# Expert outputs scaled and biased in one VectorE step, with the gated bias made ahead by ScalarE

## The chip, the cores and the metric

The kernel runs on one core of a Trainium2 chip. The metric is the device time of one execution in microseconds (us); the median of several runs is compared. Engine names in the rows: PE is TensorE (matmul), PEld its weight loads, DVE is VectorE, ACT is ScalarE, POOL is GpSimd, SP is SyncE, which here only issues DMAs.

## The reference

A graph attention layer is followed by a layer of eight experts, both with a residual. N is 4096 rows, D is 512.

```python
x = x + gnn(layernorm(x), key, value, adj, ...)      # masked softmax attention, 4096 x 4096
# experts, on h = layernorm(x):
gate = softmax(h @ Wg + bg)                          # 8 experts
topk_vals, topk_idx = top_k(gate, 2)
gate_sparse = einsum('bsk,bske->bse', topk_vals, one_hot(topk_idx, 8))
gate_sparse = gate_sparse / sum(gate_sparse, -1)
y = einsum('bsi,eoi->bseo', h, We) + be              # be: one bias row of 512 per expert
x = x + einsum('bseo,bse->bso', y, gate_sparse)
```

Each row therefore receives two terms of the form gate * (h @ We[e].T + be[e]).

## The kernel before

**Attention.** Up to about 1543 us the kernel folds weights, projects keys and values, and goes over 32 tiles of 128 rows: scores, mask, softmax, product with the values. Its last tiles are routed (normalised, gate logits, top two, ranks within the expert, indirect DMA of each row to a slot of its expert) while the experts already start. Of these late steps the text names the routing exponent `gap_exponent` (ScalarE, L1021), the picks (VectorE, L1364) and the rank product (TensorE, L1756).

**Experts.** Rows are grouped by expert into blocks of 128 slots: 39 blocks for the first half of the rows, 39 for the second, 78 in all, numbered 0 to 77 in the order in which they are processed. That order is fixed: 33 blocks of the first half, 33 of the second, then six pairs. A block is a `Step` with `first` (its number), `h` (its half) and buffer numbers. All engines walk the same list, each in its own queue, and meet at semaphores:

- SP loads the block's rows and its two extra columns, row number and gate (`load_block`, L657 and L658 in the first half, L650 in the second).
- TensorE, for blocks of the second half, transposes the rows two blocks ahead (`turn_block`, L1813), then multiplies with the expert's weights into one of four PSUM banks (`multiply_block`, `product`, L1633 to L1635: 12 matmuls).
- ScalarE, for the second half, copies the upper part of the transposed rows (`block_hi`, L1046).
- VectorE copies row number and gate (`block_lo`, L1570 and L1571), makes the lower part of the transposed rows (L1575), and two blocks later adds the bias (`block_bias`, L1583): PSUM times 1/WS plus `be_all[e]`, into one of two `y_tmp` buffers. WS is 16, by which the weights were scaled up.
- ScalarE multiplies by the gate (`block_gate`, L1053) from `y_tmp` into one of 16 `y_out` buffers.
- GpSimd adds the block to the output rows by an indirect DMA (`add_block`, L827). It waits for `y_scaled`, reads from a table whether this block can share rows with the one or two before it of the same half, and if so waits until they have landed.

The waits between them: TensorE reuses a PSUM bank after `y_biased` of four blocks before; VectorE reuses a `y_tmp` after `y_scaled` of two blocks before; ScalarE reuses a `y_out` after the add of 16 blocks before has landed; VectorE's `block_lo` waits for the same event before it overwrites row number and gate.

ScalarE's queue also issues the weight loads. An expert's weights are two transfers of 512 KB. Experts 0 to 3 (counted from 0) are loaded before the first block, the other four after the gate of the blocks in `WEIGHTS_AT`: 0, 3, 5 and 6. ScalarE has two more routing steps between the gates: `gap_exponent(T - 2)` after block 1 and `gap_exponent(T - 1)` after block 8. VectorE's routing steps lie between its bias steps, among them `route_gates(T - 1)`, with the picks, after block 9.

Of the kernel before, what the change touches and what calls it, by code (L numbers as in the profile page):

```python
# [5 lines left out]
F32 = mybir.dt.float32  # L6
F16 = mybir.dt.float16
U32 = mybir.dt.uint32
ALU = mybir.AluOpType
ACT = mybir.ActivationFunctionType  # L10
AX_X = mybir.AxisListType.X

P = 128
# [3 lines left out]
WS = 16.0  # L17


def graph_attention_moe_kernel(nc, x, adj, keyT, valueT, Wq, bq, Wk, bk, Wv, bv, WmT, bm, Wg, bg, WeT, be, outs):  # L20
# [19 lines left out]
    N, D = x.shape  # L40
    E = WeT.shape[0]
# [14 lines left out]
    SEQ = HALVES * BLOCKS  # L56
    LEAD, PAIRS = 33, 6
    AT_ONCE = 3
    WEIGHTS_AT = (0, 3, 5, 6)
    OF_HALF = [0] * LEAD + [1] * LEAD + [0, 1] * PAIRS  # L60
    AHEAD = 2
    TOKS = 16
    ROW = D + 2
    ROW_AT = D + 8
    RING = 16
    YB = 4
# [17 lines left out]
    with ctx:  # L84
        def sb(name, shape, dt):
            return ctx.enter_context(nc.sbuf_tensor(name, shape, dt))

        def sem(name):
            return ctx.enter_context(nc.semaphore(name))
# [170 lines left out]
        last_tile, first_tile, span = (spans[:, i:i + 1] for i in range(4, 7))  # L260
        tok_ids = sb("tok_ids", [P, TOKS], U32)
        tok_gates = sb("tok_gates", [P, TOKS], F32)
        tok_id = lambda b: tok_ids[:, b:b + 1]
        tok_gate = lambda b: tok_gates[:, b:b + 1]

        ps = ctx.enter_context(nc.psum_tensor("ps", [P, 8, 512], F32))

# [11 lines left out]
        y_bank = lambda b: ps[:, b, :]  # L279
# [121 lines left out]
        tokT_hi = sem("tokT_hi")  # L401
        tokT_lo = sem("tokT_lo")
        y_mm = sem("y_mm")
        y_biased = sem("y_biased")
        y_scaled = sem("y_scaled")
        y_added = [sem(f"y_added{b}") for b in range(RING)]

# [441 lines left out]
        def _(act):  # L849
# [108 lines left out]
            def load_expert(e):  # L958

                act.wait_ge(s_mm, (T - 1) * C + e + 1)  # L960
                for a in range(2):
                    nc.scalar.dma_start(we_parts[:, 2 * e + a], we_dram[2 * e + a]).then_inc(we_loaded[e], 16)
# [77 lines left out]
            def block_hi(st):  # L1040
                if not st.h:
                    return
                act.wait_ge(tokT_mm, st.i1 + 1)
                if st.i1 >= YB:
                    act.wait_ge(y_mm, st.step_of_row(YB) + 1)
                nc.scalar.activation(tokT[:, st.t4, 0], tokT_bank(st.t2).rearrange("p (k n) -> p k n", k=KC),  # L1046
                                     ACT.Copy).then_inc(tokT_hi, 1)

            def block_gate(st):
                act.wait_ge(y_biased, st.count())  # L1050
                if st.has(RING):
                    act.wait_ge(y_added[st.b8], st.added(RING))
                nc.scalar.activation(y_out[:, st.b8, :], y_tmp[:, st.b2, :], ACT.Copy,  # L1053
                                     scale=tok_gate(st.b16)).then_inc(y_scaled, 1)

            for b in range(PTR):
                act.wait_ge(pT_loaded[b], 16 * 2 * T)
            load_expert(3)
            for st in lead[:AHEAD]:
                block_hi(st)  # L1060
            for st in lead:
                block_hi(st.ahead())
                block_gate(st)
                if st.first == 0:
                    split_rows(T - 1)
                if st.first == 1:
                    gap_exponent(T - 2)
                if st.first == 8:
                    gap_exponent(T - 1)
                if st.first in WEIGHTS_AT:  # L1070
                    load_expert(4 + WEIGHTS_AT.index(st.first))
            for st in rest:
                if st.first + AHEAD < SEQ:
                    block_hi(st.ahead())
                block_gate(st)

        @block.vector
        def _(dve):
# [486 lines left out]
            def block_lo(st):  # L1565

                dve.wait_ge(tok_loaded[st.b16], st.loads())
                if st.has(TOKS):
                    dve.wait_ge(y_added[st.b8], st.added(TOKS))
                nc.vector.tensor_copy(tok_id(st.b16), tok_in[st.b16][:, D:D + 1])  # L1570
                nc.vector.tensor_copy(tok_gate(st.b16), tok_in[st.b16][:, D + 1:D + 2]).then_inc(tok_meta, 1)  # L1571
                if not st.h:
                    return
                dve.wait_ge(tokT_hi, st.i1 + 1)
                nc.vector.tensor_tensor(tokT[:, st.t4, 1], tokT_bank(st.t2).rearrange("p (k n) -> p k n", k=KC),  # L1575
                                        tokT[:, st.t4, 0], ALU.subtract).then_inc(tokT_lo, 1)

            def block_bias(st):
                e = dve.value_load(tab_expert[0:1, bass.ds(st.at, 1)], min_val=0, max_val=E - 1)
                dve.wait_ge(y_mm, st.count())  # L1580
                if st.has(2):
                    dve.wait_ge(y_scaled, st.count(2))
                nc.vector.scalar_tensor_tensor(y_tmp[:, st.b2, :], y_bank(st.bank), 1.0 / WS, be_all[:, e, :],  # L1583
                                               ALU.mult, ALU.add).then_inc(y_biased, 1)

            for st in lead[:AHEAD]:
                block_lo(st)
# [3 lines left out]
            for st in lead:  # L1591
                block_lo(st.ahead())
                if st.first == 0:
                    route_rows(T - 1)
                if st.first < E:
                    dve.wait_ge(be_loaded[st.first], BE_LOADED)
                block_bias(st)
                if st.first == 0:
                    route_low(T - 1, 1)
                if st.first == 1:  # L1600
                    route_top2(T - 2)
                if st.first == 2:
                    route_gates(T - 2)
                if st.first == 5:
                    route_slots(T - 2, 1)
                if st.first == 8:
                    route_top2(T - 1)
                if st.first == 9:
                    route_gates(T - 1)
                if st.first == 12:  # L1610
                    route_slots(T - 1, 1)
                    count_blocks(1)
                if st.first == 13:
                    sum_blocks(1)
                if st.first == 14:
                    spread_blocks(1)
                if st.first == 15:
                    mark_blocks(1)
                if st.first == 16:
                    span_blocks(1)  # L1620
# [7 lines left out]
        def _(pe):  # L1628
# [188 lines left out]
            def multiply_block(st):  # L1817
                e = pe.value_load(tab_expert[0:1, bass.ds(st.at, 1)], min_val=0, max_val=E - 1)
                pe.wait_ge(we_ready, e + 1)
                if st.h:  # L1820
                    pe.wait_ge(tokT_lo, st.i1 + 1)
                    rows = tokT[:, st.t4]
                else:
                    pe.wait_ge(tok_loaded[st.b16], st.loads())
                    rows = turned_row(st).rearrange("p (h k) n -> p h k n", h=2)
                if st.has(YB):
                    pe.wait_ge(y_biased, st.count(YB))
                product(y_bank(st.bank), [((rows[:, 0, k, :], rows[:, 1, k, :]),
                                         (we[:, e, k, 0], we[:, e, k, 1])) for k in range(KC)]).then_inc(y_mm, 1)

# [54 lines left out]
```

## Time and profile before

| | us |
|---|---|
| median of three runs | 1777.81 |
| lowest and highest | 1775.58, 1778.45 |
| the profiled execution, its own time | 1774.62 |
| its span, first to last instruction | 1772.9 |
| mean granted TensorE clock | 0.998 of full speed |

The profile is of one execution, and all rows are of it. Durations and starts in the rows are in us unless marked ns, and starts count from the first instruction. "Idle before" is how long the engine stood idle ahead of an instruction and what released it. VectorE and ScalarE can start an instruction shortly before the one ahead of it has ended, so durations of neighbours overlap a little.

### The profile page before, as it was taken

To read this page: it belongs to the slowest core of one execution; us is meant where nothing else is said; L and a number is where in the kernel's file an instruction comes from. 1 tells how busy PE (TensorE), PEld (TensorE's weight loads), DVE (VectorE), ACT (ScalarE), POOL (GpSimd) and SP (SyncE) were. 2 spreads that over 40 slices of the span, in tenths; PEclk is the share of its full clock that TensorE was granted. 3 is DMA by queue.
4 is the path that set the end of the run, shared out by engine and by line. 5 is a ranking of instruction groups with operands and counts; after the bars stand their busy time and mean duration, and the time that the engine had idled before them with its cause. 6 is when DMAs were issued, how large, how long until landed. Compare 5 with 4: busy or idle time off the path is not lost.

```text
span 1772.9 us, 32436 instructions
## 1 busy us (share of the span) xinstructions
PE 1752.0 (99%) x8486; PEld 805.6 (45%) x8486; DVE 1160.7 (65%) x3137; ACT 746.3 (42%) x1438; POOL 254.1 (14%) x285
## 2 busy tenths in 40 slices
PE   8999999999999999999999999999999999999997
PEld 3444444444444444444444444444444444444553
DVE  6988766666666666666666766666666666454443
ACT  4666454444444444444444344433333334323432
POOL 3000000000000000000000000000000000145664
PEclk9999999999999999999999999999999999999999
DMA  8788656767776777677666677788777778899994
GB/s 253 225 234 249 184 134 149 169 158 165 166 168 162 161 164 166 159 160 166 160 154 148 173 177 181 175 182 177 180 172 174 172 178 207 219 299 246 205 160 61
DMA packets 513107, 318.77 MB, mean 180 GB/s; under 512 B 402065, under 2 KB 418449, under 8 KB 513042
## 3 DMA queue, kind: packets, MB, share of 16 engines
q1 hardware_dynamic: 475442, 258.16, 61.6%
q0 software_dynamic: 16864, 34.70, 9.5%
q10 hardware_dynamic: 20736, 25.18, 4.9%
q8 instruction: 26, 0.43, 0.1%
q14 instruction: 39, 0.32, 0.1%
HBM read 151.10 MB, written 76.37 MB: 128 GB/s over the span
## 4 chain that ended last, share of the span: by engine, by line
PE 94%; DMA 3%; DVE 1%; issue 1%; ACT 1%; SPq 0%; POOLq 0%; POOL 0%; DVEq 0%; ACTq 0%
PE ps L1633 19%; PE ps L1635 19%; PE ps L1634 19%; PE ps L1739 12%; PE ps L1740 12%; PE ps L1741 12%; DMA out<-val_region,tok_ids 1%; PE ps L1813 1%; PE ps L1652 0%; PE ps L1653 0%; PE ps L1654 0%; DMA work<-q_scratch 0%; DMA turned_rows<-work 0%; PE ps L1749 0%; DVE work L1247 0%
## 5 line engine op out<-in xcount | busy, mean ns | idle before, releaser
L1633 PE MATMUL ps<-key_region,work 128*128 128x512 f16 (+1 forms) x1268 | 480.6, 379 | 0.6 <-DMA work<-q_scratch 0.6
L1635 PE MATMUL ps<-key_region,work 128*128 128x512 f16 (+1 forms) x1268 | 480.6, 379 | 0.0
L1634 PE MATMUL ps<-key_region,work 128*128 128x512 f16 (+1 forms) x1268 | 480.6, 379 | 0.0
L917 ACT ACTIVATE work<-work 128x512 f32<-128x512 f32 x256 | 161.2, 630 | 565.3 <-DVE work L1247 564.9
L1739 PE MATMUL ps<-val_region,work 128*128 128x512 f16 x1024 | 387.8, 379 | 3.7 <-DVE work L1289 1.8
L1741 PE MATMUL ps<-val_region,work 128*128 128x512 f16 x1024 | 388.0, 379 | 0.0
L1740 PE MATMUL ps<-val_region,work 128*128 128x512 f16 x1024 | 387.9, 379 | 0.0
L1247 DVE SCALAR_TENSOR_TENSOR work<-ps,r_cur,work 128x512 f32<-128x512 f32 x256 | 191.8, 749 | 148.9 <-PE ps L1635 135.4
L1269 DVE TENSOR_TENSOR work<-work 128x512 f16<-128x512 f32 x256 | 176.4, 690 | 72.2 <-ACT work L930 72.1
L1257 DVE CUSTOM_DVE_ANT_0 work<-work 128x512 f32<-128x512 f32 x256 | 177.3, 693 | 49.1 <-DVE work L1254 49.1
L925 ACT ACTIVATE work<-work,exp_bias 128x512 f32<-128x512 f32 x256 | 181.5, 709 | 63.6 <-DVE exp_bias L1265 56.9
L1635 PEld LDWEIGHTS ps<-key_region,work 128*128 128x128 f16 x1268 | 124.1, 98 | 149.6
L1633 PEld LDWEIGHTS ps<-key_region,work 128*128 128x128 f16 x1268 | 124.0, 98 | 147.8 <-issue 3.4
L1634 PEld LDWEIGHTS ps<-key_region,work 128*128 128x128 f16 x1268 | 124.1, 98 | 144.2
L930 ACT ACTIVATE work<-work,exp_bias 128x512 f16<-128x512 f32 x256 | 180.7, 706 | 0.0
L1254 DVE TENSOR_SCALAR work<-work 128x512 f32<-128x512 f32 x256 | 109.1, 426 | 108.8 <-ACT work L917 104.4
L1739 PEld LDWEIGHTS ps<-val_region,work 128*128 128x128 f16 x1024 | 99.9, 98 | 122.9 <-issue 8.8
L1741 PEld LDWEIGHTS ps<-val_region,work 128*128 128x128 f16 x1024 | 100.0, 98 | 120.9
L1740 PEld LDWEIGHTS ps<-val_region,work 128*128 128x128 f16 x1024 | 99.9, 98 | 111.8
L791 POOL COPY work<-gate 128x1 f32<-128x1 f32 x62 | 18.1, 292 | 864.9 <-DVE slots_u L1378 753.5
L827 POOL DMA_INDIRECT out<-val_region,tok_ids x78 | 120.7, 1548 | 81.5 <-DMA out<-val_region,tok_ids 54.7
L1053 ACT ACTIVATE val_region<-work,tok_gates 128x512 f32<-128x512 f32 x78 | 56.3, 721 | 158.7 <-DVE work L1583 158.7
(212 smaller groups left out, 1588.2 us busy)
## 6 DMA issues: line engine op xcount, KB each, us to landing
work<-in_adj SPq DMA_DIRECT2D x256, 256.0 KB, 2.9
turned_rows<-work SPq DMA_DIRECT2D x33, 256.0 KB, 3.1
work<-in_valueT SPq DMA_DIRECT2D x8, 1024.0 KB, 5.7
work<-in_keyT SPq DMA_DIRECT2D x8, 1024.0 KB, 5.5
q_scratch<-work SPq DMA_DIRECT2D x8, 1024.0 KB, 5.2
work<-q_scratch SPq DMA_DIRECT2D x32, 256.0 KB, 2.7
work<-in_x SPq DMA_DIRECT2D x32, 256.0 KB, 3.0
work<-in_WeT ACTq DMA_DIRECT2D x64, 128.0 KB
```

Of the source, the lines that this page charges most:

```text
L917: nc.scalar.activation(w[:, c * CW:(c + 1) * CW], s_adj[:, c % 2, :], ACT.Abs).then_inc(abs_done, 1)
L925: nc.scalar.activation(prob[:, c % 2, :], w[:, c * CW:(c + 1) * CW], ACT.Exp, bias=exp_bias[:, :], scale=1.0 / SS, accum_out=sum_part[:, c ...
L930: nc.scalar.activation(p_split[:, c, 0:CW], w[:, c * CW:(c + 1) * CW], ACT.Exp, bias=exp_bias[:, :], scale=1.0 / SS).then_inc(p_hi, 1)
L1247: nc.vector.scalar_tensor_tensor(s_adj[:, c % 2, :], s_bank(c), r_cur[:, :], adj_in[:, c % ADJ, :], ALU.add, ALU.mult).then_inc(s_read, 1)
L1257: nc.vector.tensor_tensor_reduce(out=masked, in0=s_adj[:, c % 2, :], in1=masked, scale=1.0, scalar=-3.0e38, op0=ALU.add, op1=ALU.max, accu ...
L1269: nc.vector.tensor_tensor(p_split[:, c, CW:2 * CW], prob[:, c % 2, :], p_split[:, c, 0:CW], ALU.subtract).then_inc(p_lo, 1)
L1633: nc.tensor.matmul(bank, st[0], mv[0], start=(k == 0), stop=False)
L1634: nc.tensor.matmul(bank, st[0], mv[1], start=False, stop=False)
L1635: last = nc.tensor.matmul(bank, st[1], mv[0], start=False, stop=(k == n - 1))
L1739: nc.tensor.matmul(bank, st[0], mv[0], start=first, stop=False)
L1740: nc.tensor.matmul(bank, st[0], mv[1], start=False, stop=False)
L1741: last = nc.tensor.matmul(bank, st[1], mv[0], start=False, stop=final)
```

## The change

The bias step and the gate step are put together in another order: gate * (y/WS + be) is computed as y * (gate/WS) + (gate * be).

- VectorE's `block_lo` makes one more [128, 1] column, `tok_gates_ws`: the gate divided by WS.
- ScalarE's `block_gate` reads the expert's number from the table and multiplies the expert's bias row by the gate, into `y_tmp`. It waits for the gate column, for the bias row to be loaded (first eight blocks) and for `y_scaled` of two blocks before, and raises `be_gated`.
- VectorE's `block_bias` multiplies PSUM by `tok_gates_ws` and adds `y_tmp`, straight into `y_out`, and raises `y_scaled`. It waits for `be_gated`, for the add of 16 blocks before, and for the product. It reads no expert number any more.
- TensorE reuses a PSUM bank after `y_scaled` of four blocks before.
- `WEIGHTS_AT` becomes 2, 5, 7 and 8, and ScalarE waits for the tables before it starts on each part of the list.

```diff
-    WEIGHTS_AT = (0, 3, 5, 6)
+    WEIGHTS_AT = (2, 5, 7, 8)
...
+        tok_gates_ws = sb("tok_gates_ws", [P, TOKS], F32)
...
+        tok_gate_ws = lambda b: tok_gates_ws[:, b:b + 1]
...
             def block_gate(st):
-                act.wait_ge(y_biased, st.count())
-                if st.has(RING):
-                    act.wait_ge(y_added[st.b8], st.added(RING))
-                nc.scalar.activation(y_out[:, st.b8, :], y_tmp[:, st.b2, :], ACT.Copy,
-                                     scale=tok_gate(st.b16)).then_inc(y_scaled, 1)
+                e = act.value_load(tab_expert[0:1, bass.ds(st.at, 1)], min_val=0, max_val=E - 1)
+                act.wait_ge(tok_meta, st.count())
+                if st.first < E:
+                    act.wait_ge(be_loaded[st.first], BE_LOADED)
+                if st.has(2):
+                    act.wait_ge(y_scaled, st.count(2))
+                nc.scalar.activation(y_tmp[:, st.b2, :], be_all[:, e, :], ACT.Copy,
+                                     scale=tok_gate(st.b16)).then_inc(be_gated, 1)
...
+            act.wait_ge(tables_done, 1)
             for st in lead:
                 block_hi(st.ahead())
                 block_gate(st)
...
+            act.wait_ge(tables_done, 2)
             for st in rest:
...
                 nc.vector.tensor_copy(tok_id(st.b16), tok_in[st.b16][:, D:D + 1])
+                nc.vector.tensor_scalar(tok_gate_ws(st.b16), tok_in[st.b16][:, D + 1:D + 2], 1.0 / WS, None, ALU.mult)
                 nc.vector.tensor_copy(tok_gate(st.b16), tok_in[st.b16][:, D + 1:D + 2]).then_inc(tok_meta, 1)
...
             def block_bias(st):
-                e = dve.value_load(tab_expert[0:1, bass.ds(st.at, 1)], min_val=0, max_val=E - 1)
+                dve.wait_ge(be_gated, st.count())
+                if st.has(RING):
+                    dve.wait_ge(y_added[st.b8], st.added(RING))
                 dve.wait_ge(y_mm, st.count())
-                if st.has(2):
-                    dve.wait_ge(y_scaled, st.count(2))
-                nc.vector.scalar_tensor_tensor(y_tmp[:, st.b2, :], y_bank(st.bank), 1.0 / WS, be_all[:, e, :],
-                                               ALU.mult, ALU.add).then_inc(y_biased, 1)
+                nc.vector.scalar_tensor_tensor(y_out[:, st.b8, :], y_bank(st.bank), tok_gate_ws(st.b16),
+                                               y_tmp[:, st.b2, :], ALU.mult, ALU.add).then_inc(y_scaled, 1)
...
-                if st.first < E:
-                    dve.wait_ge(be_loaded[st.first], BE_LOADED)
                 block_bias(st)
...
                 if st.has(YB):
-                    pe.wait_ge(y_biased, st.count(YB))
+                    pe.wait_ge(y_scaled, st.count(YB))
```

## Rows read from the trace of the kernel before

**Rows 1.** The page: the span, and the shares of the chain that ended last.

```profile
span 1772.9 us, 32436 instructions
PE 94%; DMA 3%; DVE 1%; issue 1%; ACT 1%; SPq 0%; POOLq 0%; POOL 0%; DVEq 0%; ACTq 0%
```

**Rows 2.** Busy time by stretch, in us; the first line names the columns.

```profile
core 0: us, PE busy (x) PEld busy (x) DVE busy (x) ACT busy (x) POOL busy (x), PEclk, DMA share, GB/s
1580.00:1680.00 100.00, 100.00 (x503) 50.48 (x502) 49.79 (x171) 34.47 (x54) 59.53 (x41) 1.00 0.99 232
1720.00:1773.00 53.00, 42.89 (x213) 21.16 (x211) 18.18 (x50) 14.97 (x24) 27.25 (x18) 0.92 0.53 68
```

**Rows 3.** Waits of TensorE from 1541 us to the end: total, times, longest.

```profile
PE ps L1633 <- issue: 0.2, 1, 0.2
```

**Rows 4.** Groups by line and shape, 1545 us to the end: busy, mean ns, idle before.

```profile
L1053 ACT ACTIVATE val_region<-work,tok_gates 128x512 f32<-128x512 f32 x78 | 56.3, 721 | 158.7 <-DVE work L1583 158.7
L1583 DVE SCALAR_TENSOR_TENSOR work<-ps,work 128x512 f32<-128x512 f32 x78 | 54.0, 692 | 60.8 <-PE ps L1635 54.0 <-issue 4.7 <-ACT val_region L1053 1.5
L1571 DVE COPY tok_gates<-val_region 128x1 f32<-128x1 f32 x58 | 8.4, 145 | 0.0
```

**Rows 5.** One line of the attention stage, VectorE: ns min/median/max.

```profile
L1289 DVE SCALAR_TENSOR_TENSOR work<-ps,inv_sum,work x32: 745/747/751, 272.6 to 1543.2; 128x512 f32<-128x512 f32 x32
```

**Rows 6.** Timeline around block 9, VectorE, ScalarE and TensorE: start, duration.

```profile
1562.60 0.85 ACTq L962 DMA_DIRECT2D key_region<-we_halves  x2
1569.46 0.20 ACT L1021 ACTIVATE egap<-gap 128x1 f32<-128x1 f32 x1 [0.76 <-DVE gap L1349]
1570.29 0.69 DVE L1583 SCALAR_TENSOR_TENSOR work<-ps,work 128x512 f32<-128x512 f32 x1 [0.62 <-PE ps L1635]
1571.87 0.17 DVE L1364 TENSOR_TENSOR picked<-pick 128x8 f16<-128x8 f32 x1
1574.71 0.17 PE L1756 MATMUL ps<-picked,tri_half 128*128 128x8 f16 x1
```

**Rows 7.** Timeline, blocks 61, 69, 75 and 77: VectorE, ScalarE, then GpSimd.

```profile
1718.11 0.69 DVE L1583 SCALAR_TENSOR_TENSOR work<-ps,work 128x512 f32<-128x512 f32 x1 [0.17 <-PE ps L1635]
1741.01 0.69 DVE L1583 SCALAR_TENSOR_TENSOR work<-ps,work 128x512 f32<-128x512 f32 x1 [0.37 <-PE ps L1635]
1763.04 0.69 DVE L1583 SCALAR_TENSOR_TENSOR work<-ps,work 128x512 f32<-128x512 f32 x1 [1.90 <-PE ps L1635]
1763.76 0.72 ACT L1053 ACTIVATE val_region<-work,tok_gates 128x512 f32<-128x512 f32 x1 [1.87 <-DVE work L1583]
1722.08 1.54 POOL L827 DMA_INDIRECT out<-val_region,tok_ids  x1 [1.04 <-DMA out<-val_region,tok_ids]
1744.11 1.54 POOL L827 DMA_INDIRECT out<-val_region,tok_ids  x1 [1.00 <-DMA out<-val_region,tok_ids]
1760.99 1.54 POOL L827 DMA_INDIRECT out<-val_region,tok_ids  x1 [1.17 <-DMA out<-val_region,tok_ids]
1766.14 1.54 POOL L827 DMA_INDIRECT out<-val_region,tok_ids  x1 [1.04 <-DMA out<-val_region,tok_ids]
```

**Rows 8.** The chain that ended last, two adds of blocks 73 and 75: start, us.

```profile
1755.35 4.97 DMA out<-val_region,tok_ids
1760.99 4.34 DMA out<-val_region,tok_ids
```

**Rows 9.** Block 12's meta copy (VectorE), and the DMA queues from 1560 to 1564 us.

```profile
1574.50 0.15 DVE L1570 CAST tok_ids<-val_region 128x1 uint32<-128x1 f32 x1 [2.46 <-DMA val_region<-slots]
q10 hardware_dynamic: 260, 0.98, 59.9%
q1 hardware_dynamic: 178, 0.23, 17.9%
```

**Rows 10.** First loads of the second half, and the first transposes that need one.

```profile
1618.11 3.41 SPq L650 DMA_DIRECT2D work<-slots  x3
1623.97 0.60 PE L1813 MATMUL ps<-ident,work 128*128 128x128 f32 x4
```

More of the change, by code:

```diff
@@ L403, in graph_attention_moe_kernel @@
         y_mm = sem("y_mm")
-        y_biased = sem("y_biased")
+        be_gated = sem("be_gated")
         y_scaled = sem("y_scaled")
```

## The prediction

> **What bounds the kernel now.** I read the page first: the chain that ended last is 94% TensorE, DMA 3%, and everything else about 1% each [rows 1]. A kernel like that gains from a shorter vector step only where TensorE stands still, so the next view is the busy time by stretch, cut at the expert stage, which is where the edited lines run. From 1580 to 1680 us TensorE is busy for 100.00 of 100 us, while VectorE has 50 us free and ScalarE 66 [rows 2]. From 1720 to the end it is busy 42.89 of 53 us: it works up to 1720 + 42.89 = 1762.9 and is idle only after that. The waits say the same of the whole stage: from 1541 us to the end TensorE lost 0.2 us, once, to nothing that the profile can name [rows 3]. So in the expert stage there is one stretch in which anything other than TensorE sets the end: the 10 us tail from 1762.9 to 1772.9.
>
> In the tail the last block, number 77, goes through three engines in turn [rows 7]. VectorE starts its bias step at 1763.04 (0.69 us), ScalarE's gate starts at 1763.76 and ends at 1764.48, GpSimd starts the indirect add at 1766.14, and then the add lands and the program ends. From the start of the vector step to the start of the add it is 3.10 us: 1.44 us until ScalarE's end, and 1.66 us in GpSimd's own queue (reading the overlap word, settling, issuing). Block 69 shows the same 3.10 us (1741.01 to 1744.11); block 61, where GpSimd still has a backlog, 3.97 us (1718.11 to 1722.08). So the backlog of adds is gone before the end, and the last adds follow the data.
>
> **The change part by part.**
>
> *The step removed from the tail.* Before, a block's result is ready for the add 1.44 us after VectorE starts on it. After, VectorE does it in one instruction, and the sum `y_scaled` comes at its end. That instruction has a form which L1583 does not have: the scalar is one value per partition, not an immediate. The nearest row is L1289, same engine, operation, shape and source in PSUM, with a per-partition scalar: 0.747 us, over 32 instructions [rows 5]. The other end is L1583's own 0.692 [rows 4]. I take 0.747, since its operands are the same in kind. Gain at the end of each block: 1.44 - 0.75 = 0.69 us (0.75 with the other end).
>
> *Whether the tail takes it.* GpSimd adds block 75 before 77, and where two blocks of one half may share tokens the later add waits for the earlier to land. The chain shows block 73's add landing after 4.97 us and 75's after 4.34 [rows 8]; 75's lands at 1765.33 and 77's starts 0.81 us later, so in this execution the data and the landing arrive at practically the same time. Block 75's own add (1760.99) starts 0.67 us after 73's landing at 1760.32. If these adds follow the data, as the constant 3.10 us says, all of them move earlier by 0.69 and the landings with them: full gain. If from the backlog of block 61 on each add only follows the landing two blocks before, nothing moves. Bounds of the gain: 0 and 0.75 us. I take 0.69, as the 3.10 us is the same at 69 and 77 while the landings differ by 0.6 us.
>
> *VectorE's other edits.* It drops reading the expert number into a register and gains one copy-like instruction on 128x1 per block; its neighbour L1571 takes 0.145 us [rows 4]. With the 0.055 us of the other form that is at most 78 x 0.20 = 15.6 us, spread over 220 us in which VectorE idles half of the time [rows 2]. Cost 0; without that cover it would be 0.2 us a block. The three last blocks have no such copies behind them.
>
> *ScalarE's edits.* The same 0.721 us activation with the same per-partition scale [rows 4], now on the bias row, plus the register read. It waits for VectorE's result two blocks back instead of the one in hand, so the 158.7 us that ScalarE waited for L1583 [rows 4] become slack ahead. Nothing waits for it in the steady stage: block 77's product needs block 75's sum, 5 us earlier.
>
> *The added wait, at its worst.* VectorE now waits for ScalarE's `be_gated`. ScalarE's queue is in order, and after block 8 it holds the routing exponent (until 1569.66), then the weight load that now follows it (0.85 us for two issues) and then block 9's gate (0.72) [rows 6]: 1571.23 plus a register read that the trace does not show; between 0 and 0.65 us, since 0.62 us of idle ahead of block 9's vector step [rows 6] is the nearest thing to it. VectorE's step for block 9 started at 1570.29; it moves to 1571.2 to 1571.9, 0.9 to 1.6 us later. Behind it are the gates of the last tile, up to the picks at 1571.87 + 0.17 = 1572.04, and TensorE's rank product needs those at 1574.71 [rows 6]. The margin is 2.67 us, so 1.1 to 1.8 us remain. Cost 0; TensorE would lose what goes beyond 2.67.
>
> *The moved weight loads.* Gates run two blocks ahead, and the places of the four loads were shifted by two, so experts 5 and 6 leave at about the same time. Expert 7's does not: it left at 1562.60 and now stands behind the exponent of block 8, so not before 1569.7, 7 us later [rows 6]. Expert 4's stands behind the exponent of block 1, by the order of the code about a block and a half later (some 4 us at 2.75 us a block, [rows 7]: 22.03 us for the eight blocks 69 to 77). Both are needed many blocks later. What matters is whom they meet. Block 12's rows landed just before 1574.50 and TensorE began that block right behind the rank product of 1574.71 [rows 6, 9]: 0.2 us of margin. Four megabytes of weights were the reason: from 1560 to 1564 the weights' queue q10 had 59.9% of the engines and the rows' queue q1 only 17.9% [rows 9]. Later in the stage the first rows of the second half leave SP at 1618.11, and TensorE transposes them at 1623.97 [rows 10]. With expert 7 out of the first crowd I expect block 12 no later than now. I cost it 0; bounds: a stall below if it is later (the third rival), nothing above.
>
> The Trainium skill (DMA: Bandwidth & Descriptors, "Queues, rings and completion order") says that each DMA engine goes round robin over the queues that have work, a packet at a time. The trace agrees in kind: q1 fell to 17.9% while q10 was busy. By that rule any token load issued while expert 7 is moving is slowed, which would put the risk on blocks 16 to 18 rather than on 12.
>
> *Sum.* Profiled execution 1774.62 us (span 1772.9 and 1.72 around it): 1774.62 - 0.69 = 1773.9. The median of the runs shown is 1777.81, 3.2 us above that execution; the same difference gives **1777.1 us**. The runs before span 1775.58 to 1778.45, so one can tell about 0.2% (3.6 us) from no change; 0.69 us is 0.04%.
>
> **The rivals.**
>
> *The adds set the tail, not the data.* For it: landings and data tie at blocks 75 and 77 [rows 7, 8]. Against it: the constant 3.10 us. Gain 0 to 0.2: 1777.7.
>
> *The moved weights starve the token loads; slower.* Place: TensorE's first product of block 12, or of the blocks after it. An expert is two transfers of 512 KB; at the 0.98 MB that q10 moved in 4 us [rows 9] that is 4.3 us. If one whole expert comes in front of block 12 that did not before, TensorE stalls 4.3 - 0.2 = 4.1 us; sharing the engines, about half of it. It decides the sign once the lateness passes 0.2 + 0.69 = 0.9 us. Time at half: 1777.1 + 2.0 = 1779.1; at the whole: 1781.2. Against it: the same bytes were queued before, and one expert now leaves later than block 12's load.
>
> *The token loads were already late in ordinary runs; faster.* The unprofiled median is 3.2 us above the profiled execution, and with 0.2 us of margin at block 12 some of it can be a stall there. If expert 7's delay removes it: 1777.8 - 3.2 - 0.7 = 1773.9. For it: the margin. Against it: the difference may as well lie around the span.
>
> *The change does not do what it says*, and ScalarE's gate comes late for the last blocks. Block 77's gate waits only for 75's sum, about 5 us earlier. No time differs from now, 1777.8; nearly excluded.
>
> **How the numbers follow.** Forecast 0.62, adds bound 0.17, weights late 0.12, loads freed 0.07, no effect 0.02. Beyond 0.2% lies the worse third of the weights (0.04) and more than half of the freed loads (0.04); for what I have not seen I add 0.02 to each side. Faster 0.06, within 0.88, slower 0.06. Range: the forecast with the spread of the runs (1775.6 - 0.7 to 1778.5), widened to most of the late weights above and towards the freed loads below: 1774.6 to 1779.6.
>
> **What would show it.** In the profile after: `y_scaled` by one vector instruction of about 0.75 us; from its start to the add's about 2.4 us at blocks 69 to 77 instead of 3.1; TensorE still busy up to about 1762.9 with no wait of more than some tenths after 1541 us; the end about 0.7 us nearer to TensorE's last product. I am wrong if TensorE shows a wait on a DMA in blocks 9 to 20 or at the first transposes of the second half, if VectorE waits for ScalarE long enough to reach the rank products, or if the last adds keep their old times.

## The result, and the profile after

The change made the kernel slower: 1790.73 us median of 5 runs (1785.73 to 1791.56) against 1776.39 us of the kernel before in the same session (1775.25 to 1778.45, 5 runs). The ratio is 1.0076 with a 95% interval of 1.0065 to 1.0087; like all ratios below it is the recorded estimate over all runs, which differs a little from the quotient of the medians. The prediction was 1777.1 us, "within 0.2%" at 0.88, and its range ended at 1779.6: it was wrong. The profiled execution took 1791.56 us with a span of 1789.8, so 16.9 us more than the span of [rows 1].

The page after, its span and the chain that ended last:

```profile
span 1789.8 us, 32533 instructions
PE 87%; DMA 5%; DVE 4%; ACT 1%; issue 1%; SPq 1%; POOLq 0%; POOL 0%; ACTq 0%; DVEq 0%
```

TensorE's part of the chain fell from 94% to 87%, and DMA and VectorE took its place. So the first question is where TensorE stood still. Its waits from 1541 us to the end, after (total, times, longest):

```profile
PE ps L1755 <- DMA work<-work: 6.9, 1, 6.9
PE ps L1639 <- issue: 4.8, 3, 3.1
PE ps L1762 <- DVE picked L1371: 1.2, 1, 1.2
PE ps L1639 <- DVE val_region L1591: 0.8, 1, 0.8
```

That is 13.7 us where [rows 3] had 0.2. The largest is one wait of 6.9 us on a transfer that the prediction never mentions: `work<-work`, the transposing DMA of `turn_rows` that turns the last routed tile for its gate logits (L1755). The second line is the first products of three token blocks. Blocks 9 and 10 (1.0 and 3.1 us) waited for rows that came late: VectorE copies their extra columns at 1576.61 and 1582.44, right behind their landing. The other 0.7 us stands ahead of block 8, whose rows had landed by 1560.41; it comes right behind the late gate logits, and the trace names no cause. Timeline after, around that transfer (start, duration; SPq and ACTq rows are the issue of a DMA):

```profile
1551.35 1.28 SPq L563 DMA_TRANSPOSE work<-work  x1
1551.73 0.93 ACTq L964 DMA_DIRECT2D key_region<-we_halves  x2
1570.63 0.38 PE L1755 MATMUL ps<-wg_split,work 128*128 128x16 f16 x8 [6.90 <-DMA work<-work]
1582.61 0.39 PE L1639 MATMUL ps<-key_region,val_region 128*128 x1 [3.07 <-issue]
```

And before, the same two issues and the next expert's:

```profile
1547.78 0.82 ACTq L962 DMA_DIRECT2D key_region<-we_halves  x2
1551.77 1.70 SPq L561 DMA_TRANSPOSE work<-work  x1
1556.96 0.82 ACTq L962 DMA_DIRECT2D key_region<-we_halves  x2
```

Before, expert 4's load (the first of the ACTq rows) left 4.0 us ahead of the transposing DMA; after, 4 us later as predicted, it leaves 0.4 us behind it. The view of DMA issues has a column for the median time from issue to landing (the last number). Before, then after:

```profile
work<-work SPq DMA_TRANSPOSE x1, 6.1
```

```profile
work<-work SPq DMA_TRANSPOSE x1, 19.2
```

It is not only that one transfer. The DMA queues from 1560 to 1564 us after (packets, MB, and the time packets took as a share of 16 engines):

```profile
DMA packets 151, 0.17 MB, mean 42 GB/s; under 512 B 97, under 2 KB 97, under 8 KB 151
q0 software_dynamic: 29, 0.06, 80.1%
q1 hardware_dynamic: 103, 0.04, 73.2%
q10 hardware_dynamic: 19, 0.07, 34.2%
```

The same four microseconds before, whose queues are in [rows 9]:

```profile
DMA packets 537, 1.42 MB, mean 355 GB/s; under 512 B 86, under 2 KB 86, under 8 KB 536
```

Read the shares and the rate together: after, the engines are occupied (the shares of the three queues add up to 187%, before to 105%) and hardly anything moves, 42 GB/s instead of 355. A packet of the weights' queue q10 is open for 0.342 x 64 / 19 = 1.2 us on average (16 engines times 4 us are 64), before for 0.599 x 64 / 260 = 0.15 us. From 1564 to 1568 the rate is 59 GB/s, from 1568 on 310 again. Packets stand open in all queues; this is no sharing of a full bandwidth.

What follows from it in the stage (stretches after; PEclk is the granted clock):

```profile
core 0: us, PE busy (x) PEld busy (x) DVE busy (x) ACT busy (x) POOL busy (x), PEclk, DMA share, GB/s
1563.00:1570.60 7.60, 0.73 (x4) 0.12 (x2) 0.00 (x0) 0.00 (x0) 0.00 (x0) 0.80 1.10 141
1570.60:1574.00 3.40, 2.69 (x14) 1.25 (x15) 0.00 (x0) 0.00 (x0) 0.82 (x1) 0.50 1.09 302
1592.00:1595.00 3.00, 3.00 (x9) 1.04 (x7) 0.72 (x2) 0.10 (x1) 0.00 (x0) 0.52 1.04 368
```

After the idle stretch TensorE runs at half its clock, the level of 1.2 GHz, and once more from 1592 to 1595, although it is busy in all 3.00 us there. In both stretches a product follows the one before after 0.42 us, as here; at full clock it is 0.22 (1595.50 and 1595.71, just behind the second stretch):

```profile
1592.26 0.63 PE L1641 MATMUL ps<-key_region,val_region 128*128 x1
1592.68 0.63 PE L1639 MATMUL ps<-key_region,val_region 128*128 x1
```

The slow products cost 1.3 us from 1571.69 on and 1.7 from 1591.44 on, 3.0 together. The gates of the last tile come late too, with everything that stands behind them. ScalarE, VectorE and TensorE after, to compare with [rows 6]:

```profile
1584.90 0.20 ACT L1023 ACTIVATE egap<-gap 128x1 f32<-128x1 f32 x1 [22.00 <-DVE gap L1356]
1584.91 0.90 ACTq L964 DMA_DIRECT2D key_region<-we_halves  x2
1587.30 0.75 DVE L1591 SCALAR_TENSOR_TENSOR val_region<-ps,tok_gates_ws,work 128x512 f32<-128x512 f32 x1 [2.12 <-ACT work L1058]
1588.94 0.17 DVE L1371 TENSOR_TENSOR picked<-pick 128x8 f16<-128x8 f32 x1
1589.16 0.10 PEld L1762 LDWEIGHTS ps<-picked,tri_half 128*128 128x128 f16 x1 [1.69 <-DVE picked L1371]
```

ScalarE stands 22.00 us at the routing exponent, expert 7's load leaves at 1584.91 instead of 1562.60, block 9's step moves from 1570.29 to 1587.30, and the rank product now waits for the picks.

**The account.** The two kernels share their 936 products one to one, so the starts can be compared. This execution reached the stage 0.3 us earlier (the last residual step starts at 1542.88, before at 1543.16) and gained another 0.3 at the place of the wait in [rows 3]. At the four places where TensorE waits it lost 7.9, 1.2, 3.2 and 2.3 us, 14.6 in all, and 3.0 in the slow products: 17.0 us. (The 14.6 are more than the 13.7 of the list, which counts idle time from the end of a product, 0.38 us after its start, though the next one can start after 0.22.) TensorE's last product starts at 1779.58 instead of 1762.51, 17.07 later; what follows it is 0.17 shorter, which makes the 16.9.

**The tail.** The edited lines themselves, grouped by shape (busy, mean ns, idle before):

```profile
L1591 DVE SCALAR_TENSOR_TENSOR val_region<-ps,tok_gates_ws,work 128x512 f32<-128x512 f32 x78 | 58.5, 751 | 97.9 <-PE ps L1641 93.2 <-ACT work L1058 4.7
L1058 ACT ACTIVATE work<-work,tok_gates 128x512 f32 x77 | 55.5, 722 | 56.5 <-DVE tok_gates L1579 33.4 <-DVE val_region L1591 15.2 <-issue 5.6
L1578 DVE TENSOR_SCALAR tok_gates_ws<-val_region 128x1 f32<-128x1 f32 x58 | 8.4, 145 | 0.0
```

Block 77 after, TensorE's last product, VectorE's step and the add:

```profile
1779.58 0.38 PE L1641 MATMUL ps<-key_region,work 128*128 x1
1780.45 0.75 DVE L1591 SCALAR_TENSOR_TENSOR val_region<-ps,tok_gates_ws,work 128x512 f32<-128x512 f32 x1 [2.19 <-PE ps L1641]
1782.86 1.54 POOL L829 DMA_INDIRECT out<-val_region,tok_ids  x1 [1.39 <-DMA out<-val_region,tok_ids]
```

The last product before:

```profile
1762.51 0.38 PE L1635 MATMUL ps<-key_region,work 128*128 x1
```

From the start of the step to the start of the add it is 2.41 us instead of the 3.10 of [rows 7]: the 0.69 us is there. But the last block's step starts 0.87 us after the last product's start, before 0.53 (1763.04 - 1762.51), so from product to add only 0.35 us is gained (3.28 against 3.63).

### The profile page after: what moved, and what is told of

Same layout as the page of the kernel before. It is cut to its first block, busy times and chain, and to the rows that moved or that the text cites. A ratio compares the mean times of both kernels' runs of the same rounds, so it can differ in the third digit from the quotient of the medians.

```text
span 1789.8 us, 32533 instructions
## 1 busy us (share of the span) xinstructions
PE 1756.1 (98%) x8486; PEld 806.5 (45%) x8486; DVE 1169.6 (65%) x3215; ACT 750.7 (42%) x1438; POOL 257.8 (14%) x285
## 4 chain that ended last, share of the span: by engine, by line
PE 87%; DMA 5%; DVE 4%; ACT 1%; issue 1%; SPq 1%; POOLq 0%; POOL 0%; ACTq 0%; DVEq 0%
PE ps L1639 16%; PE ps L1640 16%; PE ps L1641 16%; PE ps L1745 12%; PE ps L1746 12%; PE ps L1747 12%; DMA val_region<-slots 1%; DMA work<-in_x 1%; PE ps L1819 1%; DMA out<-val_region,tok_ids 1%; DVE work L1129 0%; PE ps L1658 0%; PE ps L1659 0%; PE ps L1660 0%; DVE stats L1157 0%
## 5 line engine op out<-in xcount | busy, mean ns | idle before, releaser
L829 POOL DMA_INDIRECT out<-val_region,tok_ids x78 | 120.5, 1545 | 92.8 <-DMA out<-val_region,tok_ids 60.4
L1591 DVE SCALAR_TENSOR_TENSOR val_region<-ps,tok_gates_ws,work 128x512 f32<-128x512 f32 x78 | 58.5, 751 | 97.9 <-PE ps L1641 93.2
```

## The experiments

Theory A: expert 4's load, put beside the transposing DMA of the last tile, makes both and everything else in the DMA engines slow; the rest follows. Theory B: the new order of waits (VectorE behind ScalarE's `be_gated`, ScalarE's queue behind the exponent) makes the late stage. Theory C: expert 7's late load does. All ratios are to the kernel before on the same chip: 1776.26 us (25 runs) for the first four, 1776.02 (19 runs) for the next four, 1777.02 (11 runs) for the last two. "Offset" is the start of a weight load's issue minus that of the transposing DMA's, in the profiled execution.

**e1: the changed kernel with expert 4's load alone put back.**

```diff
-    WEIGHTS_AT = (2, 5, 7, 8)
+    WEIGHTS_AT = (0, 5, 7, 8)
```

> The kernel after, with expert 4's weight load alone put back to the place behind block 0 (WEIGHTS_AT 0, 5, 7, 8). Theory A (collision: expert 4's load, which left at 1551.73 us, met the transposing DMA of the last routed tile, issued at 1551.35 us, and the DMA engines nearly stood still until 1567 us): the transposed tile lands before TensorE needs it at about 1564 us, TensorE's wait of 6.9 us there is gone and so are the later waits on rows of tokens; time 1774 to 1778 us, ratio to before 0.998 to 1.001. Theory B (the new order of waits between ScalarE and VectorE, or the adds that leave earlier, make the stall, and the place of the load is immaterial): as the kernel after, ratio 1.005 to 1.009. Theory C (what hurts is expert 7's load, 22 us later than before): as the kernel after too.

Measured 1776.06 us, ratio 1.0007 (0.9997 to 1.0016); profiled span 1772.5. The whole loss is gone with one load moved. Waits of TensorE in e1, all that is left, and the landing of the transposing DMA:

```profile
PE ps L1639 <- DVE val_region L1591: 1.0, 1, 1.0
```

```profile
work<-work SPq DMA_TRANSPOSE x1, 6.0
```

What B and C accuse is still in e1, except that expert 7 is 7 us late there and not 22; the other 15 us came from the stall itself. Its block 9, in the timeline:

```profile
1569.31 0.20 ACT L1023 ACTIVATE egap<-gap 128x1 f32<-128x1 f32 x1 [6.00 <-DVE gap L1356]
1569.32 0.88 ACTq L964 DMA_DIRECT2D key_region<-we_halves  x2
1571.68 0.75 DVE L1591 SCALAR_TENSOR_TENSOR val_region<-ps,tok_gates_ws,work 128x512 f32<-128x512 f32 x1 [0.98 <-ACT work L1058]
1573.32 0.17 DVE L1371 TENSOR_TENSOR picked<-pick 128x8 f16<-128x8 f32 x1
```

VectorE does wait for ScalarE's gate, 0.98 us, and starts at 1571.68; the picks end at 1573.49 and the rank product does not wait. Expert 7 leaves at 1569.32, 7 us later than before, and no block waits for it. In the changed kernel its load left at 1584.91, when most of the waiting was over. B and C fall.

**e2: the kernel before, with expert 4's load alone moved late.**

```diff
-    WEIGHTS_AT = (0, 3, 5, 6)
+    WEIGHTS_AT = (1, 3, 5, 6)
```

> The kernel before with nothing changed but expert 4's weight load, put behind block 1 and the exponent there (WEIGHTS_AT 1, 3, 5, 6), so that it leaves at about 1552.2 us, half a microsecond behind the transposing DMA. Theory A (collision): TensorE waits 4 to 8 us for the gate logits of the last tile and some us for rows of tokens; ratio 1.004 to 1.010. Theories B and C (it takes the new order of waits, or expert 7's late load): no wait, ratio 0.999 to 1.001.

Measured 1784.54 us, ratio 1.0056 (1.0039 to 1.0072). Moving the load alone, with none of the new arithmetic, makes the kernel before slower. The waits of TensorE and the landing in e2:

```profile
PE ps L1633 <- issue: 6.3, 5, 2.8
```

```profile
work<-work SPq DMA_TRANSPOSE x1, 11.7
```

The expected wait on the gate logits did not come: 1551.78 + 11.7 = 1563.5, just in time for them, and the loss was taken by the token rows behind it (5.3 of the 6.3 us, blocks 9 to 11). The collapse is milder, 181 and 205 GB/s from 1556 to 1564.

**e3: the changed kernel, expert 4 back and expert 7 one place earlier**, `WEIGHTS_AT = (0, 5, 6, 7)`.

> The kernel after with expert 4's load behind block 0 and expert 7's ahead of the second exponent (WEIGHTS_AT 0, 5, 6, 7). Theory A: as with expert 4's load alone put back, ratio 0.998 to 1.001; VectorE's step for block 9 waits about 0.9 us less for ScalarE, since the load no longer stands between the exponent and block 9's gate, and if TensorE waited for the picks of the last tile, that wait is gone. Theory B: ratio 1.005 to 1.009. Theory C: better than with expert 4's load alone put back by several us.

Measured 1777.51 us, 1.0005 (0.9995 to 1.0015): expert 7's place is worth nothing that shows in the time. The profiled execution, the slowest of ten, does have one wait: 2.1 us at 1575.13, for the rows of block 11.

**e4: the changed kernel with all four loads behind the transposing DMA**, `WEIGHTS_AT = (6, 7, 8, 9)`.

> The kernel after with all four weight loads later (WEIGHTS_AT 6, 7, 8, 9): expert 4's leaves at about 1560 us, when the transposing DMA of the last tile (issued at about 1551.4 us) should be through, experts 6 and 7 behind the second exponent at about 1570 us. Theory A: no collapse, TensorE does not wait for the gate logits, ratio 0.998 to 1.002 (a small loss can come from weights that arrive while tokens are loaded). Theory B: ratio 1.005 to 1.009. Theory C: worse than the kernel after, since two experts leave late.

Measured 1775.14 us, 0.9994 (0.9985 to 1.0004), span 1772.5. Expert 4 leaves 8 us later than in the kernel before, later than in the changed one too, and costs nothing, so lateness is not what hurts. It has the lowest ratio here, and still can't be told from the kernel before.

**e5: the changed kernel, the last tile moved by a plain DMA in place of the transposing one.** The gates of the last 128 tokens are not the reference's.

```diff
-                sp.dma_start_transpose(ynT, row_split).then_inc(ynT_loaded, 16)
+                if isl(t, T):
+                    sp.dma_start(ynT.rearrange("p f n -> p (f n)"), row_split).then_inc(ynT_loaded, 16)
+                else:
+                    sp.dma_start_transpose(ynT, row_split).then_inc(ynT_loaded, 16)
```

> The kernel after, expert 4's load where it is (1551.7 us), but the last routed tile goes to its place by a plain DMA of the same 256 KB instead of a transposing one; the tile is not transposed then, so the gates of the last 128 rows are not the reference's. Theory A1 (it takes the transposing DMA: its many small packets and the weights' packets hold each other up): no wait of TensorE for the gate logits over 0.5 us, ratio 0.998 to 1.002. Theory A2 (a mere crowd of bytes in 1552 to 1568 us, whatever their form): as the kernel after, ratio 1.005 to 1.009.

Measured 1776.83 us, 1.0005 (0.9995 to 1.0016). The load leaves 0.4 us behind the plain transfer, as close as in the changed kernel, and the engines move 251 to 351 GB/s from 1552 to 1564. So the loss needs the transposing DMA; the same bytes copied plainly land in (view of issues, e5):

```profile
work<-work SPq DMA_DIRECT2D x1, 256.0 KB, 6.9
```

**e6 and e7: the offset varied**, `WEIGHTS_AT = (1, 5, 7, 8)` and `(3, 5, 7, 8)`.

> The kernel after with expert 4's load one place earlier, behind block 1 and its exponent (WEIGHTS_AT 1, 5, 7, 8): it leaves at about 1550.7 us, some 0.6 us ahead of the transposing DMA instead of 0.4 us behind it. An expert took some 5 us from issue to landing, so the two still overlap. Theory A1: still a collapse, TensorE waits some us, ratio 1.003 to 1.009. If only a weight load issued behind the transposing DMA is held up: ratio 0.998 to 1.002.

> The kernel after with expert 4's load one place later, behind block 3's gate (WEIGHTS_AT 3, 5, 7, 8): it leaves at about 1554.5 to 1555 us, 3.5 us behind the transposing DMA, which takes 6 us and more to land. Theory A1: a part of the collapse, TensorE waits 0 to 6 us, ratio 1.000 to 1.007. Theory A2 (crowd of bytes): as the kernel after, 1.005 to 1.009.

e6: 1791.84 us, 1.0086 (1.0059 to 1.0112), the load 1.0 us ahead of the transposing DMA. e7: 1785.96 us (1778.24 to 1790.14, 10 runs), 1.0043 (1.0029 to 1.0057). Its edit did not give the offset that was meant: in the profiled execution (1790.14 us) the load left at 1551.10, 0.6 us behind, so e7 says little beyond the changed kernel itself. Its runs spread over 12 us, and a trace shows only one of them; that the meeting differs from one to the next is a guess.

**e8: the changed kernel with the transposing DMA moved on SP's queue behind the rows of blocks 9 and 10.**

```diff
+            for st in lead[9:11]:
+                load_block(st)
             turn_rows(T - 1)
-            for st in lead[9:13]:
+            for st in lead[11:13]:
                 load_block(st)
```

> The kernel after with expert 4's load where it is, but SP issues the transposing DMA of the last routed tile two blocks of token loads later, at about 1554.5 us instead of 1551.35 us. Theory A (the two meet): expert 4's 1 MB is mostly through by then, so the collapse is smaller or gone; TensorE may wait up to 3 us for the tile, since it starts later; ratio 0.999 to 1.003. If the place of the weight load alone mattered, and not whom it meets: as the kernel after, ratio 1.005 to 1.009.

Measured 1791.15 us, 1.008 (1.0063 to 1.0097). The expected relief missed. The transposing DMA went out 2.7 us behind expert 4's load, but expert 5's followed it by 1.0 us and expert 6's by 5.0. Timeline and waits of e8:

```profile
1552.84 0.85 ACTq L966 DMA_DIRECT2D key_region<-we_halves  x2
1555.58 7.06 SPq L563 DMA_TRANSPOSE work<-work  x1
1556.56 0.84 ACTq L966 DMA_DIRECT2D key_region<-we_halves  x2
```

```profile
PE ps L1757 <- DMA work<-work: 14.1, 1, 14.1
PE ps L1641 <- issue: 0.8, 1, 0.8
```

The rate is 318 and 290 GB/s from 1556 to 1564 here and falls later, to 148 from 1564 to 1568 and to 165 and 191 from 1572 to 1580, around the landing at 1578.8. So it did not help to separate the two by 2.7 us, with another load 1.0 us behind; which of the two loads holds the transposing DMA is not shown.

**e9: expert 4's load issued by SP, right behind the transposing DMA in the same queue.**

```diff
             turn_rows(T - 1)
+            sp.wait_ge(s_mm, (T - 1) * C + 5)
+            settle()
+            for a in range(2):
+                sp.dma_start(we_parts[:, 8 + a], we_dram[8 + a]).then_inc(we_loaded[4], 16)
...
-                if st.first in WEIGHTS_AT:
+                if st.first in WEIGHTS_AT[1:]:
```

> Expert 4's load as late as in the changed kernel, but issued by SP, right behind the transposing DMA of the last tile and in the same queue, so that the two cannot be taken in turn packet by packet from two queues. Theory A-queues (it takes two queues whose packets alternate): the transposing DMA is worked off first, the load follows, no collapse; 1776 +- 1.5, ratio 0.999 to 1.001, no wait of TensorE on the gate logits, DMA above 250 GB/s from 1556 to 1564. Theory A-any (any load close behind the transposing DMA slows it, whichever queue): wait on the gate logits of 6 us or more, 1784 to 1792, ratio 1.0045 to 1.009. The token rows of blocks 9 to 12 stand behind the load on SP's queue here, so by either theory a wait of up to 4 us on block 9's or 10's rows may come on top, which does not count for the verdict; the wait on the gate logits does.

Measured 1782.45 us, 1.0034 (1.0022 to 1.0047). By time alone it fits neither theory; the expectation had made the wait on the gate logits the test. Landing and waits of e9:

```profile
work<-work SPq DMA_TRANSPOSE x1, 5.4
```

```profile
PE ps L1643 <- issue: 3.3, 1, 3.3
PE ps L1643 <- DVE val_region L1595: 0.7, 1, 0.7
```

The transposing DMA lands after 5.4 us, the fastest of all, no wait on the gate logits remains, and the engines move 276 and 360 GB/s from 1556 to 1564. What e9 loses is the other price that was expected, token rows that stand behind a megabyte on their own queue. With the load in the same queue there is no collapse. That it takes another queue is not shown by this alone: the offset was 1.6 us, and no run has a load from the other queue at 1.6. At 2.1 there is one, expert 3's load behind the transposing DMA of the tile before (1535.60 in the kernel before), and that DMA lands after 3.1 us, so the delay alone may have been enough.

**e10: half of expert 4 back behind block 0's gate, the other half where the change put it.**

```diff
+                if st.first == 0:
+                    load_expert(4, (0,))
+                if st.first == 2:
+                    load_expert(4, (1,))
-                if st.first in WEIGHTS_AT:
+                if st.first in WEIGHTS_AT[1:]:
```

> The changed kernel with the first half of expert 4 (512 KB) back behind the gate of block 0 and only the second half where the change put it, so half of the bytes meet the transposing DMA. If the loss goes with the bytes that leave beside the transposing DMA: about half of the changed kernel's 14 us, 1781 to 1785, ratio 1.003 to 1.005, wait on the gate logits 2 to 5 us. If it goes by whether they meet at all: 1788 to 1792, ratio 1.007 to 1.009. If half an expert is worked off before the transposing DMA's first packets: no loss, 1776.

Measured 1784.25 us (1779.45 to 1790.42, 6 runs), 1.0048 (1.0035 to 1.0062): half the bytes beside it, a bit over half of the loss. The profiled execution is the fastest of its runs, and its landing:

```profile
work<-work SPq DMA_TRANSPOSE x1, 9.0
```

All profiled executions side by side (offsets of the loads near it; the transposing DMA from issue to landing; TensorE's waits from 1541 us on):

| kernel | offsets, us | landing, us | waits, us |
|---|---|---|---|
| before | -4.0, +5.2 | 6.1 | 0.2 |
| e1 | -6.0, +4.2 | 6.0 | 1.0 |
| e3 | -6.2, +3.1, +4.7 | 6.4 | 2.1 |
| e4 | +5.8 | 7.3 | 1.1 |
| e5, plain DMA | +0.4, +4.6 | 6.9 | 1.2 |
| e9, same queue | +1.6, other queue +3.1 | 5.4 | 4.0 |
| e10, halves | -4.8, +0.8, whole +4.5 | 9.0 | 4.1 |
| e2 | +0.6, +5.6 | 11.7 | 6.3 |
| after | +0.4, +4.9 | 19.2 | 13.7 |
| e7 | +0.6, +4.2 | 21.7 | 13.5 |
| e6 | -1.0, +4.4 | 22.7 | 13.4 |
| e8 | -2.7, +1.0, +5.0 | 23.2 | 14.9 |

Where all loads leave 4 us or more ahead, or 3 us or more behind, the transposing DMA lands in 6 to 7.3 us; with a load of another queue between 1.0 ahead and 1.0 behind, in 9 to 23. Where the edges lie between these offsets no run shows.

The distance of the issues is only a stand-in, though. The kernel before has such neighbours once in its attention stage, expert 1's load 1.15 us ahead of a transposing DMA:

```profile
1480.12 1.05 ACTq L962 DMA_DIRECT2D key_region<-we_halves  x2
1481.27 3.01 SPq L555 DMA_TRANSPOSE work<-work  x1
```

That DMA lands after 8.8 us (the median of its line is 4.0), but the rate stays at 320 and 354 GB/s from 1480 to 1488. Packets under 512 bytes, of which a transposing DMA makes many (1367 of them from 1556 to 1560 in the kernel before, 34 in e5), move there mostly from 1488 to 1492 (1705), when the load is through. In the changed kernel 704 and 528 of them move from 1552 to 1560 beside 33 and 115 packets of the load's queue. That the two must move at the same time is an inference from this; no run varies it alone.

## Why the prediction was wrong

*The moved weight loads: the step that failed.* It was costed at 0, "bounds: a stall below if it is later". Two of its parts held: expert 4 left 4 us later (1551.73 against 1547.78) and expert 7 behind the exponent (1569.32 in e1). The error was in whom they meet. I looked at block 12's rows and at the second half's first rows, because those had visible margins, and never listed the DMA that SP issues at 1551.77, the very time to which my own "some 4 us" moved expert 4. e1 takes the whole loss away and e2 brings 0.56 of the 0.76% into the kernel before: in the profile 14.6 us at the waits and 3.0 us of half clock.

The list alone would not have priced it. In the kernel before the tile landed at 1551.77 + 6.1 = 1557.9, and TensorE first needed it here:

```profile
1564.15 0.35 PE L1749 MATMUL ps<-wg_split,work 128*128 128x16 f16 x8
```

With 6 us of margin a delay by a shared bandwidth, 4.3 us for a megabyte, comes to nothing. In the changed kernel the tile landed 13.1 us later than before, counted from its issue.

*The rival "moved weights starve the token loads"* had the right family and sign, with chance 0.12, but its place (block 12, where the first wait came at the gate logits ahead of block 8) and price were wrong. It divided bandwidth: a megabyte at the rate of [rows 9] is 4.3 us, so no stall over 4.1. The rate itself fell from 355 to 42 GB/s, which no division of it contains.

The round robin by packets of the Trainium skill (DMA: Bandwidth & Descriptors, "Queues, rings and completion order") was cited for it. The trace agrees that the three queues are open at once; taking turns at a constant rate would have left the 355 GB/s, and the measured 42 decides. The blocks 16 to 18 at which that rule put the risk show no wait in e1, where expert 7 leaves at 1569.32.

Where no load of another queue is near, the transposing DMA lands in 6.0 to 7.3 us, and the plain copy of e5, with a load 0.4 us behind it, in 6.9. With a load as near, the transposing DMA took 19.2. The Trainium skill (Advanced Engine Details and Errata, "X-Bar Transpose (TRN2)") says that transposing DMAs are as fast as regular ones. The first figures agree with it, the last does not.

*The step removed from the tail, and whether the tail takes it.* VectorE's step takes 751 ns (747 predicted), and the add starts 2.41 to 2.43 us after the step's start (2.4 predicted) in blocks 73, 75 and 77: the adds follow the data, and the rival in which they bound the tail falls. The sum of 0.69 was too large by half all the same: in the changed kernel, e1, e4, e6 and e10 alike the very last step starts 0.87 us behind the last product's start, in the kernel before and e2 0.53; the blocks before it stand at 0.51 to 0.53 in both. From product to add 0.35 us is left. What delays that one instruction was not found. From the start of the add to the end of the program it is between 6.76 and 6.99 us in all of these, so from the last product to the end 0.17 to 0.23 us remain in after, e1 and e4. That no run could have told from nothing.

*VectorE's and ScalarE's other edits* have the sizes predicted (the new copy-like instruction 145 ns, the gate on the bias row 722 against 721) and cost 0: in e1, which has all of them, the ratio is 1.0007 and TensorE waits 1.0 us in all. That 1.0 us, once at 1556.20, was not foreseen; by time it is within what the runs can tell. The trace puts it down to VectorE's new step, but the last one to end before had ended at 1555.58. It stands right behind a rank product (1555.03), like the 0.4 to 0.8 us in after, e5, e6, e7, e9 and e10 and the 0.2 of [rows 3], so that the new order of waits makes it is not shown. One slip of the prediction costs nothing: by the code it is ScalarE's gate of block 77 that needs block 75's sum, and TensorE's product needs block 73's.

*The added wait, at its worst.* Predicted 1571.2 to 1571.9 for block 9's step and no loss at the rank product. e1, without the collapse, has 1571.68 and no wait. The margin is thin: in e5, also without the collapse but with later rows, the picks end at 1576.47 and hold the rank product back by 0.3 us. In the changed kernel it is 1587.30 and 1.20 us, because the exponent itself came 15 us late.

*Loads freed* did not happen: e4, with the loads out of the way, is at 0.9994, and no run shows the gain of 3 us. *No effect* falls by its mechanism: the gated bias was there in time, and VectorE's last step waited for the product.

## What to carry to other kernels

When an edit moves the issue of a transfer, list every transfer that all other queues issue within some microseconds of its new time, by kind and not only by bytes, before costing it at nothing; the neighbours with a visible margin need not be the ones that it hits, and a price by bytes and rate need not bound what they cost each other (here 4.3 us against 13.1 for the one DMA). Here a transposing DMA with a bulk load from another queue beside it was such a neighbour, and a load 6 us ahead of it (e1) or 6 us behind (e4) kept them apart at no cost. The waits of TensorE in its dense stage also cost clock afterwards: 3.0 us on top of 14.6 here, and 1.6 us in each of e2, e9 and e10, whose longest waits were 2.8 to 3.3 us.

## What the runs showed of the hardware

In the expert stage a transposing DMA of 128 rows (256 KB) lands in 5.4 to 7.3 us, and with 1 MB of plain loads from another queue issued within 1.0 us of it in 11.7 to 23.2 us; the median of its line over the whole kernel before is 3.2 us. Around such a meeting all queues of the changed kernel together move 42 to 153 GB/s in the stretches from 1552 to 1568 us, before 265 to 355. In e4 all queues move 145 GB/s from 1552 to 1556, with the transposing DMA in flight and no weights' packet beside it, so it is the 42 and 59 that stand out; there the mean packet of the weights' queue is open 1.2 us where before it was 0.15. Half the bytes give 9.0 us in the fastest run and 0.48% of loss instead of 0.76%. With a plain copy in its place, or the load behind it in its own queue, nothing of this shows. Which part of the DMA path blocks is not shown. And the granted clock fell to 0.52 from 1592 to 1595 us while TensorE was busy all the time; it had been at 1.00 from 1576 to 1590, with TensorE busy 4.15 of the 8.00 us from 1576 to 1584 and 0.20 of the 2.00 from 1588 to 1590.
